# Second-layer weighting ahead of TensorE's sum, gathered expert results, nine steps a group

### What is the reference?

```python
x = x + L0_gnn(norm(x), adj, ...)                    # stage A
# L0_ffn: 6 experts of three layers, the two best of each token      stages R, B, Z
h1 = relu(einsum('bsd,edh->bseh', f, expert_w1) + expert_b1)
h2 = relu(einsum('bseh,ehf->bsef', h1, expert_w2) + expert_b2)
expert_out = einsum('bsef,efo->bseo', h2, expert_w3) + expert_b3
x = x + sum(routing_weights[..., None] * take_two_best(expert_out))
x = x + L1_gnn(norm(x), adj, ...)                    # units of stage C, one a group
# L1_ffn: 8 experts, norm, scale and shift, 128 -> 512 -> 128, gelu, the two best    stage D
h = gelu(einsum('end,edh->enh', xe, W1) + b1)
y = einsum('enh,ehd->end', h, W2) + b2
x = x + sum(weights[..., None] * take_two_best(y))
```

### What does the change do?

- Z: VectorE multiplies the second hidden layer of an expert (128 x 512) by the routing weights of its tokens, which one DMA a unit spreads over all partitions; TensorE then sums the six experts, and the bias by a matrix product with the weights, in one bank, and VectorE adds the bank to x once a group. The weights of all eight groups are turned once, in step 19 of B. The third layer runs three steps behind the first instead of two, and Z has one step more.
- The table OFF gives a group's second graph layer and router nine steps instead of twelve.
- D, first half: SyncE stores each block's result as it lies; GpSimd gathers the rows by token, one indirect DMA a step from step 44 of D on, the rest behind its last scatter (64 in all). The second half keeps the scatter and the loads by group, whose buffers now hold all eight groups at once.
- The last weighted sums run for groups 0 to 3 within D and for the other twelve behind it, in the order LAST.

```diff
@@ -83,7 +85,7 @@
             PLAN += [("R", q - 1, 0)]
         PLAN += [("A", q, i) for i in range(5, 9)]
     PLAN += [("B", 0, i) for i in range(NB + 2)]
-    PLAN += [("Z", 0, i) for i in range(NZ + 2)]
+    PLAN += [("Z", 0, i) for i in range(NZ + 3)]
     PLAN += [("D", 0, i) for i in range(ND + 1)]
     AT = {s: k for k, s in enumerate(PLAN)}
 
@@ -99,8 +101,8 @@
     def step_of(name, g):
         return next(k for (n, k), gs in UNITS.items() if n == name and g in gs)
 
-    OFF = dict(combine=0, stats=0, nb=1, apply=1, t1=2, scaled=3, graph=4, resid=6, statsd=6, nbd=8, applyd=8,
-               t2=9, logit=10, lg=12)
+    OFF = dict(combine=0, stats=0, nb=1, apply=1, t1=2, scaled=3, graph=4, resid=5, statsd=5, nbd=6, applyd=6,
+               t2=7, logit=8, lg=9)
     OFF_LAST = dict(stats=0, nb=1, apply=1, t1=2, scaled=3, graph=4, resid=5, statsd=5, nbd=7, applyd=7,
                     t2=8, logit=9, lg=10)
     FIRST = {0: AT[("B", 0, 30)], 1: AT[("B", 0, 37)]}
@@ -108,7 +110,7 @@
     FIRST[15] = AT[("D", 0, 1)]
     for g, k in FIRST.items():
         for name, o in (OFF if g < 15 else OFF_LAST).items():
-            place(name, g, k + (11 if (name, g) in (("lg", 13), ("lg", 14)) else o))
+            place(name, g, k + o)
 
     ROUTER = dict(stats_r=0, nb_r=2, apply_r=3, rturn=4, rfirst=5, rsecond=6, rlg=7)
     for i in range(QB):
...
 
-    for i, g in enumerate(ZG):
-        for name, o in dict(wturn=1, wbias=2, wadd=3).items():
-            place(name, g, AT[("Z", 0, EB * i)] + o)
+    TURN_W = AT[("B", 0, 19)]
 
 
     RANKS_B = {AT[("A", 1, 7)]: 0, AT[("A", 2, 7)]: 1}
     CHOOSE_B = {AT[("R", q, 0)]: q for q in range(3)}
     CHOOSE_B[step_of("rlg", G - 1)] = 3
     RANKS_D = {step_of("lg", PD[q][1] - 1) + 1: q for q in range(2)}
-    FINAL = {AT[("D", 0, D0[1] + 5 + 4 * g)]: g for g in range(*PD[0])}
+
+    EARLY = 4
+    FINAL = {AT[("D", 0, D0[1] + 7 + 8 * (g + 1))]: g for g in range(EARLY)}
+    LAST = [8, 9, 4, 10, 11, 12, 13, 5, 14, 15, 6, 7]
+    ORDER = list(range(EARLY)) + LAST
 
     ctx = ExitStack()
...
@@ -262,7 +270,7 @@
         wD = sb("wD", [P, 2, G * NT])
         gapD = sb("gapD", [P, MTD])
         expD = sb("expD", [P, MTD])
-        cB = sb("cB", [P, len(ZG) * NT, 8])
+        cB = sb("cB", [P, NT, len(ZG), 8])
         cTz = sb("cTz", [P, N])
         tmp = sb("tmp", [P, MT, 8])
         pair = sb("pair", [P, 2, MT])
...
+                if u >= 4:
+                    sp.wait_ge(z_hw, u - 3)
+                sp.dma_start(wbc[:, u % 4, :], CT[8 * n + e:8 * n + e + 1, :].broadcast_to([P, N])).then_inc(w_bc[u % 4], 16)
 
             def load_d(j):
                 p = PART_D[j]
                 if j == 0:
-                    sp.wait_ge(r_lg, G)
+                    sp.wait_ge(z_hw, NZ)
                 if j == D0[p]:
...
                              XD[j * BLK:(j + 1) * BLK, :].rearrange("(t p) d -> p t d", p=P)).then_inc(dx_in[j % LX], 16)
 
+            def store_d(j):
+                sp.wait_ge(e_y, j + 1)
+                sp.dma_start(YD[j * BLK:(j + 1) * BLK, :].rearrange("(t p) d -> p t d", p=P),
+                             ybD[:, j % LZ, :, :]).then_inc(y_out[j % LZ], 16)
...
-                if g == PD[p][0]:
+                n = g - PD[1][0]
+                if n == 0:
                     for k in range(LZ):
-                        sp.wait_ge(z_out[k], 16 * BT * held(k, LZ, D0[p + 1]))
-                if g == 0:
-                    sp.wait_ge(g_used, PB[-1][1])
-                    sp.wait_ge(c_gp, G)
-                if g >= 4:
-                    sp.wait_ge(x_done, g - 3)
-                sp.dma_start(zg[g % 4].rearrange("p (c w) -> p c w", c=NT),
+                        sp.wait_ge(z_out[k], 16 * BT * (held(k, LZ, ND) - held(k, LZ, D0[1])))
+                if n >= 4:
+                    sp.wait_ge(z_in[n % 4], 16 * (n // 4))
+                sp.dma_start(zl[n].rearrange("p (c w) -> p c w", c=NT),
                              ZD[2 * N * g:2 * N * (g + 1), :].rearrange("(c p j) d -> p c (j d)", p=P, j=2)
-                             ).then_inc(z_in[g % 4], 16)
+                             ).then_inc(z_in[n % 4], 16)
 
...
             def store_x(g):
-                sp.wait_ge(x_done, g + 1)
+                sp.wait_ge(x_done, ORDER.index(g) + 1)
                 sp.dma_start(out[g:g + 1].rearrange("b (c p) d -> p (b c) d", p=P),
                              xgroup(g).rearrange("p (c d) -> p c d", c=NT)).then_inc(x_out, 16)
 
@@ -477,29 +501,39 @@
                     if i == NB + 1:
                         store_b(NB - 2)
                         store_b(NB - 1)
-                if kind == "Z" and i == 0:
+                if k == TURN_W + 1:
+                    sp.wait_ge(z_cT, 1)
+                    sp.dma_start(CT, cTz[0:len(ZG) * 8, :]).then_inc(z_ct, 16)
+
+                    sp.wait_ge(r_lg, G)
+                    sp.wait_ge(z_ct, 16)
+                    sp.wait_ge(a_res, NQ)
+                    sp.dma_start(b3_sb[0:2 * WR, :, :], b3).then_inc(b3_in, 16)
+                    for u in range(4):
+                        load_w(u)
+                if kind == "Z" and i + 2 < NZ and i >= 2:
+                    load_w(i + 2)
+                if kind == "Z" and i == 8:
 
                     sp.wait_ge(a_res, NQ)
                     for r in range(NY):
-                        sp.wait_ge(by_out[r], 16 * held(r, NY, NB))
+                        sp.wait_ge(y_out[r], 16 * held(r, NY, NB))
                     sp.dma_start(W1b, W1p).then_inc(wd_in, 16)
+                if kind == "Z" and i == 24:
                     sp.dma_start(W2b, W2p).then_inc(wd_in, 16)
                 if kind == "D":
                     for n in (range(6) if i == 0 else (i + 5,)):
                         if n < ND:
                             load_d(n)
-                if k in FINAL:
-                    load_z(FINAL[k])
-                    if FINAL[k] > 0:
-                        store_x(FINAL[k] - 1)
-            a, b = PD[1]
-            store_x(a - 1)
-            for g in range(a, a + 4):
+                    if 3 <= i < D0[1] + 3:
+                        store_d(i - 3)
+                if k - 1 in FINAL:
+                    store_x(FINAL[k - 1])
+            store_x(EARLY - 1)
+            for g in range(*PD[1]):
                 load_z(g)
-            for g in range(a, b):
+            for g in LAST:
                 store_x(g)
-                if g + 4 < b:
-                    load_z(g + 4)
             sp.wait_ge(x_out, 16 * G)
 
...
@@ -604,6 +638,24 @@
                                             bass.IndirectOffsetOnAxis(ap=idx[:, j % 12, t:t + 1], axis=0),
                                             ybD[:, j % LZ, t, :], None).then_inc(z_out[j % LZ], 16)
 
+            def gather_z():
+
+                for k in range(LZ):
+                    pool.wait_ge(y_out[k], 16 * stored_d(k, D0[1]))
+
+                pool.wait_ge(g_used, PB[-1][1])
+                pool.wait_ge(c_gp, G)
+                for g in range(*PD[0]):
+                    if g >= 4:
+                        pool.wait_ge(x_done, ORDER.index(g - 4) + 1)
+                    z = zg[g % 4].rearrange("p (c j d) -> p c j d", c=NT, j=2)
+                    for c in range(NT):
+                        for j in range(2):
+                            pool.indirect_dma_start(z[:, c, j, :], None, YD[:, :],
+                                                    bass.IndirectOffsetOnAxis(ap=slotD[:, j, g * NT + c:g * NT + c + 1], axis=0)
+                                                    ).then_inc(z_gath[g % 4], 16)
+                            yield
+
             def some_of(work, n):
                 for _ in range(n):
                     if next(work, 0) == 0:
@@ -611,7 +663,7 @@
 
             for g in range(QB):
                 power_a(g)
-            more = iter(())
+            more, back = iter(()), gather_z()
             for k, (kind, p, i) in enumerate(PLAN):
                 if kind == "A" and i == 0 and p < 3:
                     if p >= 1:
@@ -642,13 +694,16 @@
                     last = AT[("D", 0, 0 if q == 0 else D0[1])]
                     rate = -(-2 * NT * (PD[q][1] - PD[q][0]) // (last - k))
                     rate = max(rate, 4)
-                if kind == "D" and i >= 3:
+                if kind == "D" and i >= D0[1] + 3:
                     scatter_z(i - 3)
+                    if i >= D0[1] + 5:
+                        some_of(back, 1)
                 some_of(more, rate if kind != "A" and k - 1 >= min(RANKS_D) else 0)
                 if kind == "D" and i in D0:
                     some_of(more, 10 ** 6)
             scatter_z(ND - 2)
             scatter_z(ND - 1)
+            some_of(back, 10 ** 6)
 
         @block.tensor
         def _(pe):
...
@@ -851,36 +906,37 @@
                 mm(bank[1][:, :], ewp_sb[:, e, D:2 * D], h1z[:, u % 2, :], start=True, stop=True).then_inc(z_p2, 1)
 
             def z_third(u):
-                e = u % EB
```

(154 more changed lines are left out.)

31 lines of the change are left out of this document (14 added, 17 removed).

### What does the profiler show before the change?

How to read it: one execution, slowest core, us unless ns; L and a number is a source line. 1 busy time by engine, 2 the same in 40 slices (tenths; PEclk the granted TensorE clock), 3 DMA queues, 4 the chain that set the end, 5 groups by cost and what they waited for, 6 DMA issues and landing times.

```text
span 1015.6 us, 15963 instructions
## 1 busy us (share of the span) xinstructions
PE 884.0 (87%) x4920; PEld 677.4 (67%) x4920; DVE 538.2 (53%) x1863; ACT 425.2 (42%) x958; POOL 441.2 (43%) x498
## 2 busy tenths in 40 slices
PE   8999999998998789999987997997967689999970
PEld 3555555445766657777665766996966579999970
DVE  4772572706454557786666755557412134555527
ACT  3216052261766444656444553453421224444430
POOL 4121067571006524500006774364777777555550
PEclk9999898999999899999987998998997889999995
DMA  9999001210336352100001112121322134344318
GB/s 260 215 181 281 6 16 52 69 54 20 88 104 160 100 195 66 40 2 1 1 1 38 51 53 77 48 69 48 90 69 69 58 97 136 112 133 133 88 48 248
DMA packets 112820, 90.76 MB, mean 89 GB/s; under 512 B 11274, under 2 KB 103440, under 8 KB 112484
## 3 DMA queue, kind: packets, MB, share of 16 engines
q1 hardware_dynamic: 99556, 62.58, 24.9%
q0 software_dynamic: 13184, 27.16, 8.5%
HBM read 41.18 MB, written 48.53 MB: 88 GB/s over the span
## 4 chain that ended last, share of the span: by engine, by line
PE 62%; POOL 16%; DVE 9%; issue 8%; DMA 2%; ACT 2%; DVEq 0%; POOLq 0%; SPq 0%; ACTq 0%
POOL xd_slots L594 12%; PE bank L953 9%; PE bank L965 9%; PE bank L749 6%; PE bank L905 5%; PE bank L696 5%; POOL zd_rows L603 3%; PE bank L844 3%; PE bank L851 3%; PE bank L859 3%; DVE xs L1690 2%; PE bank L765 2%; PE bank L705 2%; PE bank L770 2%; PE bank L713 2%
## 5 line engine op out<-in xcount | busy, mean ns | idle before, releaser
L1249 ACT ACTIVATE mid<-bank,mid 128x256 f32<-128x256 f32 x312 | 130.6, 471 | 213.0 <-PE bank L953 211.3
L965 PE MATMUL bank<-early,mid 128*128 x1248 | 162.8, 287 | 32.4 <-DVE mid L1681 31.6
L603 POOL DMA_INDIRECT zd_rows<-mid,idx x156 | 151.5, 971 | 89.1 <-DVE mid L1681 51.2
L965 PEld LDWEIGHTS bank<-early,mid 128*128 128x128 f32 x1248 | 154.5, 201 | 35.5 <-issue 35.4
L594 POOL DMA_INDIRECT xd_slots<-FB,slotD x96 | 96.1, 1001 | 144.0 <-DVEq L1650 115.4
L953 PE MATMUL bank<-mid 128*128 128x256 f32 x624 | 154.3, 392 | 0.0
L953 PEld LDWEIGHTS bank<-mid 128*128 128x128 f32 x624 | 118.0, 200 | 13.8
L584 POOL DMA_INDIRECT ygx<-yb_slots,slotB x64 | 61.3, 957 | 137.2 <-DMA yb_slots<-early 77.9
L1681 DVE TENSOR_TENSOR mid<-bank,early 128x256 f32<-128x256 f32 x78 | 33.0, 424 | 126.4 <-DMA zd_rows<-mid,idx 73.2
L1559 DVE SCALAR_TENSOR_TENSOR xs<-bank,cB,xs 128x128 f32<-128x128 f32 x192 | 53.7, 341 | 53.7 <-PE bank L859 51.7
L569 POOL DMA_INDIRECT xb_slots<-FB,slotB x64 | 62.8, 982 | 25.2 <-issue 19.1
(11 more groups left out here) (217 smaller groups left out, 1404.7 us busy)
## 6 DMA issues: line engine op xcount, KB each, us to landing
xd_slots<-FB SPq DMA_DIRECT2D x12, 845.0 KB, 16.3
mid<-xd_slots SPq DMA_DIRECT2D x78, 130.0 KB, 2.3
xb_slots<-zeros SPq DMA_DIRECT2D x2, 2688.0 KB, 19.3
early<-xb_slots SPq DMA_DIRECT2D x42, 128.0 KB, 2.5
yb_slots<-early SPq DMA_DIRECT2D x42, 128.0 KB, 1.9
ygx<-zd_rows SPq DMA_DIRECT2D x8, 512.0 KB, 4.1
out<-xs SPq DMA_DIRECT2D x16, 256.0 KB
fs<-zd_rows SPq DMA_DIRECT2D x8, 512.0 KB, 4.7
```

The source lines that it names most:

```text
L603: pool.indirect_dma_start(ZD[:, :], bass.IndirectOffsetOnAxis(ap=idx[:, j % 12, t:t + 1], axis=0), ybD[:, j % LZ, t, :], None).then_inc(z_ ...
L965: ins = mm(outer[j % 2][:, t * D:(t + 1) * D], hT[:, j % 2, k, t * P:(t + 1) * P], W2b[:, bass.ds(e, 1), k * D:(k + 1) * D].rearrange("p a ...
L1249: act.activation(hT[:, j % 2, c, :], bank[1 + c // 2][:, (c % 2) * BLK:(c % 2 + 1) * BLK], ACT.Gelu, bias=W1s[:, j % LW, H + c:H + c + 1]) ...
```

### How fast was the old version?

| | before |
|---|---|
| median of three runs | 1015.31 us |
| the profiled execution, its span | 1017.76 us, 1015.6 us |
| PE busy | 884.0 us (87%) |
| DVE busy | 538.2 us (53%) |
| POOL busy | 441.2 us (43%) |
| ACT busy | 425.2 us (42%) |
| granted TensorE clock, mean | 0.939 |

### What happened to the run time?

The kernel now needs 4.4% less time.

The changed kernel takes 969.78 us (median of four runs, 967.85 to 971.0) against 1015.05 us before (median of four runs, the three above and one more of 1009.6): 0.956 of the time, 95% interval 0.9519 to 0.9601, 45 us. The profiled execution has a span of 966.0 us against 1015.6 us. The mean granted clock of TensorE is 0.954 against 0.939. One run of the kernel before, on the chip of two of the experiments, was a slow one of 4957.31 us and does not enter their ratios.

The account below looks back on a forecast made before the run. The prediction took GpSimd to bound the kernel late in D's first half, and Z's scatters to wait for routing. It summed 1015 - 38 - 12 + 2 + 17 = 984 us and expected 985 us, range 971 to 1001 us.

Parts of the forecast that it names:

- Z's term: In Z, the 64 scatters of the first half's inputs wait for routing, which comes sooner: counted as 12 us saved.
- The routing's place: In Z, group 7's logits come three steps sooner at 4.8 us a step: 14 us, counted as 12 us.
- The weighting: In Z, TensorE's own work hardly shrinks, with the same 8 third-layer products a unit; no separate gain counted.
- D's first half: Late in D's first half, 78 indirect DMAs leave GpSimd; the second half's blocks start some 38 us earlier.
- The second half: In D's second half, three indirect DMAs a block take 3.78 us against TensorE's 3.7: about 2 us lost.
- The tail: Behind the last scatter, some 29 gathers remain: 45 us to the end against 28.8 us, about 17 us longer.
- the sign: Whole kernel: faster by over 0.3% at chance 0.93, within 0.3% at 0.03, slower at 0.04.
- the sum: Whole kernel: 1015 - 38 - 12 + 2 + 17 = 984 us, given as 985 us.

### Why was the prediction wrong?

The main cause of the measured 45 us is two separate gains. Storing and gathering the results of D's first half gave 22 us: alone it took 992.2 us. Giving a group nine steps instead of twelve gave 24 us more: with it the kernel took 968.2 us, and as D's first block (D is the last, sparse stage of eight experts) came 26.6 us sooner, the gain came from the stages ahead of it, Z (the dense stage of six experts) above all. The weighting, which the change is also about, gave nothing: the whole change took 969.8 us.

The step that failed is Z's term, 12 us. The prediction priced only one effect of the nine steps, a routing for D's first half that comes three steps sooner (14 us, cut to 12 us because TensorE "was nearly full up to 620 us"), and put at nothing the waits of TensorE that the shorter chain takes away. The stretch up to D's first block became 27 us shorter. TensorE was not full. From 366.0 us to D's first block at 628.6 us it was busy for 232.2 of 262.6 us, 30 us idle, and the changed kernel needs 225.2 of 234.1 us, 9 us idle:

```profile
366.00:628.60 262.60, 232.21 (x1399) 177.49 (x1399) 178.05 (x635) 133.90 (x288) 95.54 (x96) 0.95 0.14 47
```

```profile
367.50:601.60 234.10, 225.17 (x1378) 171.15 (x1379) 154.21 (x490) 128.66 (x282) 98.47 (x96) 0.97 0.35 102
```

(The kernel before, then the changed one: from Z's first product to D's first block; length, busy of PE, PEld, DVE, ACT, POOL, clock, DMA share, GB/s.)

- The routing's place: predicted 14 us, then 12. With nine steps a group but the routing held at its old step the kernel took 982.0 us against 968.2 us, 13.8 us more; by the ratios to the kernel before, which was 2.5 us slower on the chip of that run, it is 11 us, and in the traces, from B's first product to D's first block (B is the sparse stage ahead of Z), 14.8 us. So this part of the term was right, whether at 12 or at 14 us. D's first block followed the routing at 101 to 105 us in every kernel measured.
- What was missed: with the routing's step equal, nine steps a group still were 10.2 us faster than twelve (982.0 against 992.2 us; 11 us by the ratios, and 12.5 us in the traces by the same stretch). The prediction had no such term. The traces of these two kernels show what went: TensorE's waits in front of a group's second transpose fell from 9.3 us in Z to 0.8 us, and those for ScalarE in B from 11.6 to 6.0 us. One reason was tested alone, two transposes of different groups in one step on one bank (seven times, in Z 0.7 to 2.3 us of TensorE idle each). Without these clashes, and with twelve steps, the kernel took 990.8 us instead of 992.2 us, within the noise, and of 11.1 us of waits ahead of the second transposes 6.1 us stayed, now for ScalarE's normalised tiles. How the 10.2 us divide further is open.
- The weighting: the prediction counted nothing for it, as TensorE's work in Z would hardly shrink, and nothing came. It takes VectorE's work in Z from 178 to 154 us, and from Z's first product to the routing's count the time is 131.0 us against 133.9 us without it. But Z starts 4.2 us later (367.5 us against 363.3 us). One cause is in SyncE's queue: it is held for 5.4 us by a wait for a store's landing and by five loads, and TensorE waits 5.1 us for a block of B. Sending these loads seven steps later halved this wait to 2.6 us, but Z still started at 366.2 us; the kernel took 966.2 us, which the noise does not tell from 969.8 us. The rest of the late start is open. With twelve steps a group the weighting even cost 7 us (999.3 us against 992.2 us).
- D's first half: predicted 38 us sooner, measured 38.6 us. GpSimd's 78 result scatters were what VectorE waited for (64.1 us before, none after), and with the gather alone the same work of D fell from 194 to 151 us. What the prediction did not say is that 15 us of this are TensorE's busy time, at a granted clock of 0.97 instead of 0.90. The gather itself stays with GpSimd: a page of the Trainium skill, "GPSIMD Engine Reference" (section "Key points"), says to use that engine for indirect and gather DMAs. The trace has all 64 gathers on it, at 0.94 to 1.07 us each; no run here puts one elsewhere.
- The second half: predicted 2 us lost, measured 4.9 us gained, because where TensorE goes on after the last input scatter (756.3 us, and 823.0 us before) the changed kernel has 1094 matrix instructions left, or 42 blocks of 26, and the kernel before 1118, or 43: one block of 3.7 us less. GpSimd, with three indirect DMAs a block, did fall behind: its last scatter comes 7.6 us after TensorE's last product instead of 2.8 us.
- The tail: predicted 17 us longer, counted from GpSimd's last result scatter, measured 16.1 us from there (44.9 against 28.8 us). With GpSimd's lag it is 20.9 us from TensorE's end. Trailing gathers, 29 at 1.25 us, are 36 us of it.

So the sign, the 38 us of D and the tail were right, and the sum missed by 15 us, the whole of it in the stages up to D's first block: 27 us where 12 were counted. The rest nearly cancels: the second half gained 7 us more than counted, and the stretch behind TensorE's last product was 4 us longer than counted.

### What carries over to other kernels?

When a list of steps holds slack between the pieces of a dependent chain, the slack can cost twice, as here: the chain's last piece sits that many steps later, and the pieces wait on one another in ways that an engine's busy share of nine tenths hides. Before counting an engine as full, subtract its busy time from the stretch: here 30 of 263 us were free, and one table took 22 us off the stretch. And a wait put into a queue that also feeds another stage is paid there: moving it to where the awaited thing has long happened halved the wait that it caused, 5.1 to 2.6 us. To split a gain between kernels, count from the last point up to which they are the same; here that point alone moved by 4 us from one run to another.

### What did the hardware show?

- Most indirect DMAs of 128 rows cost GpSimd 0.94 to 0.97 us (a few up to 1.5 us) and 0.30 us up to the next, whether they scatter or gather and whether TensorE's blocks still run beside them or not; the last gather, 0.95 us long, landed so that VectorE went on 2.5 us after its start. The Trainium skill, "Perfetto Trace Analysis" (section "DMA Instruction — SWDGE (GPSIMD)"), says that the profiler's end of such an instruction is the end of descriptor generation, not of the data's move; the trace agrees, with 0.95 us against 2.49 us in the chain of waits.
- SyncE took about half a microsecond for each DMA that it issued (0.43 to 0.56 us around 306 us), and four loads in a row 2.49 us. In B, where each step needs a load and a store from it, five more loads and a wait were enough to starve TensorE.
- ScalarE took its work in order: the copy that TensorE waited for at 501.50 us stood behind two activations of Z and two roots of a variance. The Trainium skill, "TensorE: Matmul & The Clock Gate" (section "Architectural detail: the array is 16× 32×32, not 1× 128×128"), states the same of ScalarE and VectorE, as strict queues, and the trace agrees: the bank was ready at 499.9 us and the copy began 1.6 us later.
- TensorE's busy time is no fixed cost of its work: the same 988 or 989 matrix instructions of D kept it busy for 160.5 us where it often waited, behind VectorE, for result scatters (busy 14.0 of 20 us from 780 to 800 us, granted clock 0.83) and for 145.2 us where it did not (busy throughout from 740 to 760 us with the gather alone, granted clock 1.00, the upper of its two levels, 2.4 GHz).
